# Turning eight normalised tiles by transfers and VectorE instead of TensorE, and projecting the fourth layer behind the last aggregate

## What was changed

Tiles 4 to 7 of the third layer and 2 to 5 of the fourth are no longer transposed on TensorE. In pairs, `h` is stored to a DRAM tensor, read back by four DMAs that place 32 x 32 blocks at their transposed places (pieces of 32 numbers, 128 bytes), and VectorE turns each 32 x 32 block into `ht_work`, which shares its memory with `ht_lo`. Store, wait and loads are issued by SyncE, among its loads of the adjacency; one of these moves behind the third layer's projections. The split then reads `ht_work` in place of PSUM. The step strings change too: in the third layer the projections `J4` to `J7` move behind the aggregates `F0` to `F3`; in the fourth the first projections `J0`, `J1` move behind `O7`, the last aggregate, and `G0` stands between them and `J2`.

```diff
--- before.py
+++ after.py
@@ -32,6 +32,8 @@
 LNS = 4 * NB
 TRS = 3 * NB
 TR_LAYER = {0: 0, 2: 1, 3: 2}
+TURNED = {2: (4, 6), 3: (2, 4)}
+TURNS = tuple((l, j) for l in TURNED for j in TURNED[l])
 STORES = ((0, 4), (4, 6), (6, 7), (7, 8))
 
 ENDS = {0: BPC, BPC: BPC + 2, BPC + 2: NB}
@@ -57,12 +59,12 @@
 FIRST_POOL = ("B0 N0 N1 N2 N3 s0 b0 b1 b2 b3 b4 b5 b6 b7")
 BLOCKS_POOL = ("N0 N1 N2 N3 N4 N5 N6 N7 W1 W2")
 THIRD_POOL = ("N0 N1 N2 N3 N4 N5 N6 N7 W3 C0 W4 K0")
-BLOCKS_PE = ("b0 b1 b2 b3 a3 d4 d5 c4 c5 d6 c6 c7 d7 f4 f5 e4 P0 P1 f6 P2 P3 e5 T0 e6 e7 f7 J0 T1 T2 P4 P5 P6 T3 P7 J1 J2 J3 T4 T5 F0 T6 F1 J4 J5 T7 F2 F3 J6 J7 F4 F5 F6 F7")
-BLOCKS_ACT = ("N4 N5 B4 N6 B5 B6 N7 B7 A0 A1 n0 H0 n1 A2 A3 n2 H1 H2 R0 n3 H3 R1 n4 R2 n5 n6 H4 R3 n7 H5 H6 H7 R4 R5 R6 R7")
-BLOCKS_DVE = ("x4 s4 x5 x6 s5 s6 x7 s7 B4 B5 B6 B7 A0 A1 X0 S0 X1 S1 X2 S2 X3 S3 H0 A2 A3 X4 H1 X5 H2 S4 S5 H3 R0 X6 X7 S6 R1 S7 R2 H4 H5 H6 R3 H7 R4 R5 R6 R7")
-WEIGHTS_PE = ("O4 O5 T0 P6 T1 Q6 J0 J1 T2 T3 O7 J2 J3 T4 T5 G0 I0 J4 J5 T6 T7 G1 J6 J7 G2 I1 G3 G4 G5 G6 G7 V0 V1 V2 V3 V4 V5 V6 V7")
-WEIGHTS_ACT = ("N0 N1 H0 H1 N2 N3 H2 H3 R0 R1 N4 N5 R2 R3 H4 H5 N6 C0 G0 N7 R4 H6 H7 R5 R6 G1 R7 C1 G2 E0 E1 G3 W0 W1 E2 E3 E4 W2 W3 G4 E5 G5 G6 W4 W5 G7 E6 E7 W6 K0 W7 K1 K2 K3")
-WEIGHTS_DVE = ("X0 S0 X1 S1 X2 X3 S2 S3 H0 X4 H1 X5 S4 S5 X6 R0 H2 H3 S6 X7 S7 H4 H5 R1 R2 R3 H6 H7 R4 R5 R6 R7 P0 P1 W0 W1 P2 P3 W2 W3 P4 P5 W4 W5 D0 P6 P7 W6 Y0 Y1 Y2 Y3 W7")
+BLOCKS_PE = ("b0 b1 b2 b3 a3 d4 d5 c4 c5 d6 c6 c7 d7 f4 f5 e4 P0 P1 f6 P2 P3 e5 T0 e6 e7 f7 J0 T1 T2 P4 P5 P6 T3 P7 J1 J2 J3 F0 F1 F2 F3 J4 J5 J6 F4 J7 F5 F6 F7")
+BLOCKS_ACT = ("N4 N5 B4 N6 B5 B6 N7 B7 A0 A1 n0 H0 n1 A2 A3 n2 H1 H2 R0 n3 H3 n4 R1 n5 R2 n6 R3 n7 H4 H5 H6 H7 R4 R5 R6 R7")
+BLOCKS_DVE = ("x4 s4 x5 x6 s5 s6 x7 s7 B4 B5 B6 B7 A0 A1 X0 S0 X1 S1 X2 S2 X3 S3 H0 A2 A3 X4 H1 X5 S4 S5 H2 H3 R0 X6 X7 S6 R1 S7 R2 R3 Z4 H4 H5 Z6 H6 H7 R4 R5 R6 R7")
+WEIGHTS_PE = ("O4 O5 T0 P6 T1 Q6 O7 J0 J1 G0 J2 J3 T6 T7 I0 G1 J4 J5 J6 J7 G2 I1 G3 G4 G5 G6 G7 V0 V1 V2 V3 V4 V5 V6 V7")
+WEIGHTS_ACT = ("N0 N1 H0 H1 N2 N3 N4 N5 R0 R1 N6 H2 H3 N7 G0 R2 R3 H4 H5 H6 H7 C0 G1 R4 R5 R6 R7 C1 G2 E0 E1 G3 W0 W1 E2 E3 E4 W2 W3 G4 E5 G5 G6 W4 W5 G7 E6 E7 W6 K0 W7 K1 K2 K3")
+WEIGHTS_DVE = ("X0 S0 X1 S1 X2 X3 S2 S3 H0 X4 H1 X5 S4 S5 X6 S6 X7 S7 R0 R1 Z2 H2 H3 R2 R3 Z4 H4 H5 H6 H7 R4 R5 R6 R7 P0 P1 W0 W1 P2 P3 W2 W3 P4 P5 W4 W5 D0 P6 P7 W6 Y0 Y1 Y2 Y3 W7")
 WEIGHTS_POOL = ("N0 N1 N2 N3 N4 N5 N6 N7 K4 B0 K5 K6 K7 B1")
 LAST_PE = ("E0 E1 E2 E3 F4 F5 F6 F7 O4 O5 O6 O7")
 LAST_ACT = ("K4 K5 K6 K7")
@@ -104,6 +106,8 @@
         p_work = at("p_work", [P, RING, CH], F32, 86 * KB)
         ht_hi = at("ht_hi", [P, FB, N], F32R, 92 * KB)
         ht_lo = at("ht_lo", [P, FB, N], F32R, 100 * KB)
+        ht_work = at("ht_work", [P, FB, N], F32, 100 * KB)
+        turns = at("turns", [P, 2, FB, 2, P], F32, 68 * KB)
 
 
         wq_raw = at("wq_raw", [P, FB, D + 1], F32, 0)
@@ -164,6 +168,7 @@
         si_col = sb("si_col", [P, NB])
         si_rows = bv_row[0:BPC].rearrange("p (c n) -> p c n", c=2)
         si_d = nc.dram_tensor("si_row", (1, N), F32).ap()
+        h_d = nc.dram_tensor("h_rows", (len(TURNS), 2, P, D), F32).ap()
         esj = sb("esj", [P, NB])
         den = sb("den", [P, NB])
         esi = sb("esi", [P, NB])
@@ -205,6 +210,7 @@
         mul3_done, whi_done, wlo_done = sem("mul3_done"), sem("whi_done"), sem("wlo_done")
         r3_done, sj_done, esi_done = sem("r3_done"), sem("sj_done"), sem("esi_done")
         gh_done, g1_done, own_done = sem("gh_done"), sem("g1_done"), sem("own_done")
+        h_written, h_loaded, turn_done = sem("h_written"), sem("h_loaded"), sem("turn_done")
         ghi_done, glo_done, glo_late_done = sem("ghi_done"), sem("glo_done"), sem("glo_late_done")
 
 
@@ -231,6 +237,19 @@
         def tr_at(l, j):
 
             return TR_LAYER[l] * NB + j
+
+        def turned(l, j):
+
+            return j - j % 2 in TURNED.get(l, ())
+
+        def turn_at(l, j):
+
+            return TURNS.index((l, j - j % 2))
+
+        def tr_count(l, j):
+
+            done = [(k, i) for k in TR_LAYER for i in range(NB) if not turned(k, i)]
+            return done.index((l, j)) + 1
 
         def tr_bank(l, j):
             if l == 0:
@@ -311,11 +330,15 @@
                 sp.wait_ge(res_read, L1)
                 for s in range(NV, NV + 5):
                     load_adj(s)
-                sp.wait_ge(res_done, L1 + NB)
-                load_adj(NV + 5)
+                for l, j in TURNS:
+                    if l == 2:
+                        turn_h(l, j)
                 sp.wait_ge(pj_done, 2 * NB)
-                for s in range(NV + 6, 2 * NV):
+                for s in range(NV + 5, 2 * NV):
                     load_adj(s)
+                for l, j in TURNS:
+                    if l == 3:
+                        turn_h(l, j)
                 sp.wait_ge(setup_p, SETUP_P)
                 for c in range(2):
                     si_row(c)
@@ -330,6 +353,20 @@
                     (wk10_raw[:], halves(wk10_d)), (bk3_raw[:], bk3_d.partition_broadcast(P)),
                 ):
                     sp.dma_start(dst, src).then_inc(w_more_loaded, 16)
+
+            def turn_h(l, j):
+
+                k = turn_at(l, j)
+                slot = (l * NB + j) % HRING
+                sp.wait_ge(*h_ready(l, j + 1))
+                sp.dma_start(h_d[k].rearrange("a p d -> p a d"), h[:, slot:slot + 2]).then_inc(h_written, 16)
+                sp.wait_ge(h_written, 16 * (k + 1))
+                if k >= 2:
+                    sp.wait_ge(turn_done, k - 1)
+                for b in range(4):
+                    sp.dma_start(turns[32 * b:32 * b + 32, k % 2].rearrange("c f a (n d) -> c f a n d", d=32),
+                                 h_d[k].rearrange("a (n c) (f b d) -> b c f a n d", c=32, f=FB, b=4)[b]
+                                 ).then_inc(h_loaded, 16)
 
             def si_row(c):
 
@@ -488,14 +525,21 @@
                 if before == 1:
                     act.wait_ge(rlo_done, q - HRING)
                 elif before >= 0:
-                    act.wait_ge(tr_done, tr_at(before, k) + 1)
+                    if turned(before, k):
+                        act.wait_ge(h_written, 16 * (turn_at(before, k) + 1))
+                    else:
+                        act.wait_ge(tr_done, tr_count(before, k))
                 src = x_in if l == 0 else x
                 sc.activation(h[:, (q - 1) % HRING], src[:, j], ACT.Relu, bias=nmr[:, j:j + 1],
                               scale=rstd[:, j:j + 1]).then_inc(h_done, 1)
 
             def ht(l, j):
 
-                act.wait_ge(tr_done, tr_at(l, j) + 1)
+                if turned(l, j):
+                    act.wait_ge(turn_done, turn_at(l, j) + 1)
+                    sc.copy(ht_hi[:, :, blk(j)], ht_work[:, :, blk(j)]).then_inc(hthi_done, 1)
+                    return
+                act.wait_ge(tr_done, tr_count(l, j))
                 src = ps[:, tr_bank(l, j), 0:D].rearrange("p (a n) -> p a n", a=FB)
                 if l == 0:
                     sc.activation(ht_hi[:, :, blk(j)], src, ACT.Relu).then_inc(hthi_done, 1)
@@ -698,9 +742,19 @@
                 ve_.tensor_scalar(h[:, j % HRING], x_in[:, j], mv[:, j, 0:1], rstd[:, j:j + 1],
                                   ALU.subtract, ALU.mult).then_inc(h_dve_done, 1)
 
+            def turn(l, j):
+
+                k = turn_at(l, j)
+                dve.wait_ge(h_loaded, 16 * 4 * (k + 1))
+                ve_.transpose(ht_work[:, :, j * P:(j + 2) * P], turns[:, k % 2].rearrange("p f a n -> p f (a n)")).then_inc(turn_done, 1)
+
             def ht(l, j):
 
                 dve.wait_ge(hthi_done, tr_at(l, j) + 1)
+                if turned(l, j):
+                    ve_.tensor_tensor(ht_lo[:, :, blk(j)], ht_work[:, :, blk(j)], ht_hi[:, :, blk(j)].bitcast(F32),
+                                      ALU.subtract).then_inc(htlo_done, 1)
+                    return
                 src = ps[:, tr_bank(l, j), 0:D].rearrange("p (a n) -> p a n", a=FB)
                 if l == 0:
                     ve_.scalar_tensor_tensor(out=ht_lo[:, :, blk(j)], in0=src, scalar=0.0,
@@ -900,8 +954,9 @@
                      "H": lambda j: ht(0, j), "t": t_split, "R": lambda j: right(0, j), "M": product, "L": p_split,
                      "A": split_adj, "x": res0, "s": lambda j: stats(1, j), "B": h_split}
             blocks = {"x": res0, "s": lambda j: stats(1, j), "B": h_split, "A": at_split, "X": res1,
-                      "S": lambda j: stats(2, j), "H": lambda j: ht(2, j), "R": lambda j: right(2, j)}
-            weights = {"X": res2, "S": lambda j: stats(3, j), "H": lambda j: ht(3, j), "R": right3, "P": product3,
+                      "S": lambda j: stats(2, j), "Z": lambda j: turn(2, j),
+                      "H": lambda j: ht(2, j), "R": lambda j: right(2, j)}
+            weights = {"X": res2, "S": lambda j: stats(3, j), "Z": lambda j: turn(3, j), "H": lambda j: ht(3, j), "R": right3, "P": product3,
```

(10 more changed lines are left out.)

## What the kernel has to compute

```python
def _L2_gnn_ref(x, adj, W):
    deg = jnp.sum(adj, axis=-1, keepdims=True)
    agg = jnp.einsum('bij,bjf->bif', adj, x) / jnp.maximum(deg, EPS)
    cat = jnp.concatenate([x, agg], axis=2)
    return jax.nn.relu(jnp.einsum('bnf,of->bno', cat, W))

def _L3_gnn_ref(X, A, Wv, bv, aw, ab, Wk, bk):
    Xw = X @ Wv + bv
    sj = Xw @ aw[:d, 0]
    si = Xw @ aw[d:, 0]
    e = jax.nn.leaky_relu(sj[:, None, :] + si[:, :, None] + ab[0], negative_slope=0.2)
    alpha_matrix = A * jnp.exp(e)
    transition = alpha_matrix / (jnp.sum(alpha_matrix, axis=-1, keepdims=True) + 1e-12)
    H = 0; Xk = X
    for k in range(3):
        H = H + Xk @ Wk[k] + bk[k]
        Xk = jnp.einsum('bij,bjd->bid', transition, Xk)
    return jax.nn.relu(H)

h = jnp.maximum(_layernorm(x), 0.0); x = x + _L0(h, adj, ...)
h = jnp.maximum(_layernorm(x), 0.0); x = x + _L1(h, adj, ...)
h = jnp.maximum(_layernorm(x), 0.0); x = x + _L2_gnn_ref(h, adj, W)
h = jnp.maximum(_layernorm(x), 0.0); x = x + _L3_gnn_ref(h, adj, ...)
```

## The kernel as it stood

| | before |
|---|---|
| median of 3 runs | 205.34 us (205.27 to 205.42) |
| profiled execution | 203.67 us, span of its slowest core 201.9 us |
| TensorE matmul, busy | 197.2 us, 98% of the span |
| VectorE, ScalarE, GpSimd, busy | 131.2, 99.0, 60.6 us |
| granted TensorE clock | 0.998 to 1.0 on all cores |
| moved by DMA | 14.38 MB, mean 71 GB/s |
| chain that ended last | PE 94%, DMA 3% |

### Its profile

One profiled execution on the slowest core, in us unless ns is written; L12 is line 12 of the kernel. 1 busy time (PEld: TensorE's weight loads), 2 busy tenths in 40 slices (PEclk: granted clock), 3 DMA queues, 4 the chain that ended last, 5 costly groups with the idle time before them and its releaser, 6 DMA issues.

```text
span 201.9 us, 3523 instructions; the slowest of 8 cores (201.1 to 201.9 us)
## 1 busy us (share of the span) xinstructions
PE 197.2 (98%) x1286; PEld 180.3 (89%) x1286; DVE 131.2 (65%) x315; ACT 99.0 (49%) x218; POOL 60.6 (30%) x118
## 2 busy tenths in 40 slices
PE   7999999999999999999999999999999999999993
PEld 7899889999889898888989999999889999988893
DVE  3478769677894956337762215998569899430972
ACT  2348964655677704223662320368799986030000
POOL 2223191000282007936189401754000000077000
PEclk9999999999999999999999999999999999999999
DMA  5999602200000861990040035000121000000051
GB/s 132 263 284 284 212 0 52 56 0 0 3 2 0 177 216 26 227 247 22 3 104 0 3 55 153 0 5 0 52 37 19 0 5 0 0 3 0 0 156 52
DMA packets 9456, 14.38 MB, mean 71 GB/s; under 512 B 728, under 2 KB 4448, under 8 KB 9440
## 3 DMA queue, kind: packets, MB, share of 16 engines
q1 hardware_dynamic: 9296, 14.16, 26.7%
q10 hardware_dynamic: 144, 0.01, 0.0%
HBM read 13.11 MB, written 1.05 MB: 70 GB/s over the span
## 4 chain that ended last, share of the span: by engine, by line
PE 94%; DMA 3%; DVE 0%; SPq 0%; issue 0%
PE ps L959 27%; PE ps L961 27%; PE ps L960 27%; PE ps L1052 6%; PE ps L1054 3%; DMA wk_raw<-wk_dram 3%; PE ps L980 3%; PE ps L926 1%; PE ps L952 0%; PE ps L934 0%; DVE u L811 0%; SPq L349 0%; SPq L289 0%; DVE x L819 0%; PE ps L920 0%
## 5 line engine op out<-in xcount | busy, mean ns | idle before, releaser
L493 ACT ACTIVATE h<-x,nmr,rstd 128x256 f32<-128x256 f32 x24 | 14.5, 610 | 25.9 <-POOL nmr L380 25.8
L376 POOL TENSOR_SCALAR ve<-mv 128x1 f32<-128x1 f32 x24 | 5.6, 234 | 63.2 <-DVE mv L675 62.0
L959 PE MATMUL ps<-r,a_hi 128*128 128x258 f32 (+1 forms) x72 | 20.8, 290 | 0.0
L961 PE MATMUL ps<-r,a_lo 128*128 128x258 f32 (+1 forms) x72 | 20.3, 282 | 0.0
L960 PE MATMUL ps<-r,a_hi 128*128 128x256 f32 x72 | 20.3, 282 | 0.0
L1052 PE MATMUL ps<-r,a_hi 128*128 128x512 f32 x56 | 19.6, 393 | 0.0
L961 PE MATMUL ps<-r,p_lo 128*128 128x258 f32 x64 | 18.1, 283 | 0.0
L959 PE MATMUL ps<-r_hi,a_hi 128*128 128x258 f32 x64 | 18.1, 283 | 0.0
L960 PE MATMUL ps<-r_lo,a_hi 128*128 128x256 f32 x64 | 18.1, 283 | 0.0
L959 PE MATMUL ps<-r,p_hi 128*128 128x258 f32 x64 | 18.1, 282 | 0.0
L961 PE MATMUL ps<-r_hi,a_lo 128*128 128x258 f32 x64 | 18.0, 282 | 0.0
(11 more groups left out here) (152 smaller groups left out, 617.2 us busy)
## 6 DMA issues: line engine op xcount, KB each, us to landing
adj_in<-adjT_dram SPq DMA_DIRECT2D x13, 512.0 KB, 9.3
x_in<-x_dram SPq DMA_DIRECT2D x4, 256.0 KB, 6.7
adj_x<-adjT_dram SPq DMA_DIRECT2D x2, 512.0 KB, 9.8
wk_raw<-wk_dram SPq DMA_DIRECT2D x2, 256.0 KB, 6.8
w_raw<-w_dram SPq DMA_DIRECT2D x1, 512.0 KB, 6.0
wk_raw<-wk_dram SPq DMA_DIRECT2D x1, 512.0 KB, 7.8
adj_m<-adjT_dram SPq DMA_DIRECT2D x1, 512.0 KB, 11.6
si<-si_row SPq DMA_DIRECT2D x2, 256.0 KB, 4.5
```

Of the source, the lines that this page charges most:

```text
L376: gp.tensor_scalar(ve[:, j:j + 1], mv[:, j, 1:2], LN_EPS, 1.0, ALU.add, ALU.mult).then_inc(ve_done, 1)
L493: sc.activation(h[:, (q - 1) % HRING], src[:, j], ACT.Relu, bias=nmr[:, j:j + 1], scale=rstd[:, j:j + 1]).then_inc(h_done, 1)
L959: mm(out, a_hi_, b_hi, start=first, stop=False)
L961: return mm(out, a_lo_, b_hi, start=False, stop=last)
```

## A guess before measuring

TensorE, busy 98% of the span, was taken to bound the kernel, with waits and removed products counting one for one. 6.4 us lost less 1.8 gained made +4.6: 209.9 us, slower, range 205.0 to 218.0.

## Timing with the edit

The edit cost 5.8% of the run time.

| | before | changed |
|---|---|---|
| median of 4 runs | 205.31 us (203.47 to 205.42) | 216.51 us (216.41 to 217.55) |
| ratio | | 1.058, 95% interval 1.051 to 1.065 |
| span of the slowest core, profiled execution | 201.9 us | 214.7 us |
| lowest mean granted clock of a core | 0.998 | 0.968 |

The change costs 11.2 us by the medians. (The ratio is worked out over all runs, so it is not the quotient of the medians, 1.055.) The page of the changed kernel, slowest core (core 3): span, busy times, the granted clock in 40 slices, the packets, and the chain that ended last.

What follows compares the result with a forecast made beforehand.

Steps and rivals of the forecast that it cites:

- The removed transposes: TensorE transposes of eight tiles go: 0.44 us gained per pair of tiles, 1.8 us for four pairs.
- The length of one round trip: Normalised pair to its projection: store 2.5, loads 4.0, turn 0.8, copy 0.4, remainder 0.4, hand-overs 0.3, together 8.4 us.
- The first wait of the third layer: Projection 4 can start at 112.8 us, TensorE is there at 110.8: 2.0 us lost.
- The second pair in the third layer: Second store goes out behind the first loads, near 108.2; projection 6 ready at 116.6 against 115.6: 1.0 us lost.
- The fourth layer: Tiles 2, 3 ready at 140.5 against 137.8, 2.8 us lost; pair 4, 5 at 144.4 against 143.8, 0.6 lost.
- The 128-byte pieces: Upper end of the range: if they go slowly, each pair's chain grows some 2 us and the next store queues.

## Review

### Why the prediction had the direction and missed the size

**The main cause.** TensorE, which is busy all the time and works in a fixed order, now stands still for turned tiles, 10.3 us on the slowest core of the profiled execution, and runs at half its clock for about 8.6 us of work behind these waits (5.5 in the third layer, 3.1 in the fourth). In the third layer the cause is the round trip through DRAM: with the transfers left out and everything else kept, that stage fell from 45.2 to 38.2 us on average and had no wait at all. In the fourth layer two causes overlap, and either would do nearly alone: the loads came last on all eight cores, by 0.2 to 1.3 us, but with the transfers left out the stage fell only from 23.6 to 22.8 us, and waits of 2.9, 0.9 and 0.2 us stayed. These come in part from the order of VectorE's steps: with its turns moved forward, still without transfers, 2.0, 0 and 0.2 us were left. Over the kernel the accounts are: 7.0 and 0.8 us go with the transfers, 5.6 stay in the fourth layer without them (waits are 4.05 of them on the slowest core; the rest was not split up, and the clock fell there on five of eight cores), 1.8 are the removed transposes given back, sum +11.6 us in the profiled stages against +11.2 measured. Leaving the transfers out brought the kernel from 216.5 to 209.1 us; before the change it was 205.3.

**The removed transposes: right.** The prediction took 0.44 us for a pair of tiles, 1.8 us in all. The stretch from the first projection of the third layer to the first of the fourth took 36.1 us before. The change moves the last aggregate (2.97 us) into it and takes four tiles' transposes (0.88) out, which gives 38.2, and with the transfers left out, where TensorE had no wait, it took 38.2. The fourth layer's half of the gain was not shown by itself.

**The length of one round trip: nearly right.** The prediction gave 8.4 us from the normalised pair to its projection. Measured, from the first store's issue at 102.5 to the projection at 111.5, it is 9.0, and 9.4 for the first pair of the fourth layer. The store was quicker than assumed, 2.1 us instead of 2.5, and the loads slower, 5.2 us from the first one's issue to the turn instead of 4.0, of which SyncE spends 2.6 issuing them. The first wait of the third layer was put at 2.0 us and was 1.74 on the slowest core, 0.99 to 2.54 on the others.

**The second pair in the third layer: this term failed.** It was put at 1.0 us and was 3.65 on the slowest core, 2.13 to 3.42 on the others. The prediction let the second store go out 3.8 us after the first; it went out 4.8 us after it, because SyncE took 2.62 us to issue four loads and stood behind the wait for the first store's landing before that. The second store then took 3.2 us to land instead of 2.5 and the loads another 5.1 instead of 4.0. And one dependency was overlooked: projection 6 of the third layer needs the PSUM bank that the split of projection 4's result frees, and the changed strings of VectorE and ScalarE have that split behind those of tiles 6 and 7, so it ended at 118.1, about 0.9 us after the remainder of tile 6 was there (the profile's releaser is that split, not the tile).

**The fourth layer: the waits about right, half of the reason missed.** The prediction had 2.8 and 0.6 us; on the slowest core it was 3.69 and 0.97 (and 0.24), and the first was 2.68 to 3.69 on the eight cores, mean 3.1. It laid both on the transfers. For the first that is what the trace shows, as VectorE waited for the loads ahead of the turn, but only by 0.2 to 1.3 us; for the second it is not, as on seven of eight cores that turn started without a wait for its loads, straight behind the splits of the projections before it. With the transfers left out 2.90, 0.91 and 0.24 us stayed, because VectorE's string has the turn of tiles 2 and 3 behind the splits of projections 0 and 1, which themselves now stand behind the last aggregate. (Part of the 2.90, up to some 0.5 us, is a normalisation on ScalarE that this experiment let in ahead of the split.) The prediction did not look at that order. With the turns moved ahead of those splits on VectorE, still without transfers, the waits were 1.98 and 0.24 us and the two stages together took 58.7 us instead of 61.0; the device time, 208.2 us against 209.1, does not separate the two beyond their intervals. With the turns moved early on ScalarE too, a wait of 2.2 us for tile 7 took the place of the others and the kernel stayed at 208.9. So the place of the turns is a second cause in that layer; what an early turn brings with the transfers kept, and whether any order of these strings gets it all back, was not shown.

**The clock: no term of the sum.** The prediction counted each wait once. The granted clock went from 1.00 to 0.50 while TensorE idled for 3.65 us and stayed there for 5.5 us of work, which then took about twice as long. With the waits filled by needless products the clock stayed at 1.00 and the stretch from projection 6 of the third layer to projection 0 of the fourth took 20.5 to 20.6 us on every core, against 20.5 to 23.2 (mean 22.2) in the changed kernel; so the low clock cost 1.6 us there on average. The Trainium skill, page "TensorE: Matmul & The Clock Gate", section "Part 1: The HAM clock gate (the "warmup" mystery)", says that the throttled state is the default and activity releases it, at 1.2 and 2.4 GHz; this trace agrees, with 0.50 from 118 to 122 us, after the gap, and 1.00 again from 124 us on. Filling the waits was no cure: the kernel took 219.1 us, as the second pairs' loads came about 1 us later in both layers. The stages explain 0.4 of the 2.6 us above the changed kernel. What delays those loads stays open.

**The 128-byte pieces.** The prediction kept them for the top of its range. With the same bytes in 2 KB pieces the kernel took 212.6 us, 8.2 above the kernel before as measured beside it instead of 11.2, and its two stages together 65.1 us instead of 68.8, so the small pieces cost 3 to 4 us: a load of 64 KB lands after a median of 2.0 instead of 2.9 us, and four of them are issued in 1.7 instead of 2.6 us. The larger part of the round trip stays whatever the pieces are. The Trainium skill, page "DMA: Bandwidth & Descriptors", section "Anatomy of one DMA — SWDGE (gpsimd) path", puts the fixed part of one DMA on that path at about 2.0 us, mostly the wait until the last write is confirmed; the 2.0 us of these 64 KB loads, sent from SyncE, are of that size. By that figure a store with a load behind it would take about 4 us, an estimate; in the changed kernel it took 7.3 us from the store's issue to the turn, with 2.6 us of issuing four loads in it.

**The account of the miss.** Waits came to 10.3 us where 6.4 were forecast, 2.65 of the 3.9 more from the second pair of the third layer, and the clock, which had no term, came on top with a mean of 1.6 us behind that wait alone. The direction was right because the chain of 9 us is longer than the work in front of it, as forecast. The time lies inside the range given, but +4.6 us was forecast and +11.2 measured. The two layers changed one at a time cost 8.5 and 7.4 us, more together than the 11.2 of both; on the slowest cores stores landed in 3.1 and 3.3 us there against 2.8, and why stays open.

### What to carry to other kernels

Where one engine is busy all the time and keeps a fixed order, work taken off it pays only if the other way round is done before the engine gets there: here 1.8 us of transposes were replaced by a chain of 9 us that had 6 to 7 us of other work in front of it. Price such a chain with everything that stands in the same queue (the second pair waits for the first pair's loads to be issued), look through every engine's string for what stands ahead of the new step, and add a term for the clock when waits like these, of 2.5 to 3.7 us, are forecast. Before blaming the link that came last, leave it out: in one of the two layers most of the wait stayed, as a second chain ended just before it.

### What the runs showed of the hardware

- SyncE needs a median of 0.62 us to issue one load of 512 pieces of 128 bytes and about 0.42 us for the same 64 KB in 2 KB pieces; four in a row, 2.6 and 1.7 us, are a term of the chain.
- After 3.65 us of idling TensorE's clock stood at half for another 5.5 us of full work. The length of a wait alone did not settle it: of two cores whose first wait was 2.54 us, one had 0.53 already at 114 to 116 us and was full again at 118, the other kept 1.00 until it fell in the second wait, of 3.15 us. Without the transfers the same wait of 2.9 us was followed by half clock on five of eight cores.
- VectorE turns a 128x512 float32 tile in 32x32 blocks in 0.71 us, no more than its other operations of that size (0.75 us for a product of 128x512). The Trainium skill, page "VectorE: DVE Perf Modes", section "The three transpose paths", says it turns within 32x32 blocks only; the transposing loads of this change are the price of placing those blocks.
- With TensorE kept busy through the waits, the second pair's loads took 5.8 us instead of 4.8 from first issue to turn in the third layer, 6.0 instead of 5.0 in the fourth; on three cores SyncE took 4.0 to 4.4 us instead of 2.6 to issue the four loads, and on all cores the slowest load landed after 3.7 to 4.7 us instead of 2.8 to 3.5. Why is open.
